# Residual bias and early MLP products by accumulating DMAs, and the last unit's gate bias on VectorE

**Trace summary.** The page is one execution under the profiler, slowest core; times in us unless marked ns, Lnnn a source line. Parts: engine busy times, 40 slices in busy tenths (PEclk is TensorE's granted clock), DMA queues, the critical chain, the costliest instruction groups (busy, mean ns, idle before and its releaser), DMA issues. The chain is left out here.

```text
span 186.7 us, 4046 instructions; the slowest of 8 cores (184.5 to 186.7 us)
## 1 busy us (share of the span) xinstructions
PE 166.4 (89%) x1610; PEld 126.7 (68%) x1610; DVE 153.1 (82%) x261; ACT 114.5 (61%) x231; POOL 34.2 (18%) x67
## 2 busy tenths in 40 slices
PE   7769896979898878899999689969999999999984
PEld 6536683657867447798657469936778789575972
DVE  2398999999999999799869999899992499994512
ACT  3319689989976438671986579886800879801000
POOL 2639693230000000720020004500200000000000
PEclk9999999999999999979999999999999999999999
DMA  4899991070000000490003011930301000000101
GB/s 109 214 279 298 287 332 21 4 116 4 0 0 0 4 0 0 61 164 7 0 10 52 2 56 18 160 54 0 56 0 42 18 4 4 0 0 0 61 0 56
DMA packets 9523, 11.62 MB, mean 62 GB/s; under 512 B 960, under 2 KB 8992, under 8 KB 9248
## 3 DMA queue, kind: packets, MB, share of 16 engines
q1 hardware_dynamic: 6240, 8.21, 15.1%
q0 software_dynamic: 3264, 3.15, 11.7%
HBM read 7.16 MB, written 1.05 MB: 44 GB/s over the span
## 5 line engine op out<-in xcount | busy, mean ns | idle before, releaser
L1331 DVE TENSOR_TENSOR z_buf<-start,rk 128x2048 f32<-128x2048 f32 x16 | 35.9, 2286 | 0.6 <-PE y_ps L635 0.5
L441 POOL DMA_DIRECT2D mixed<-xnT x12 | 14.9, 1765 | 88.4 <-DVE mixed L1208 88.4
L664 PE MATMUL ring<-fc_sb,y 128*128 128x256 f32 x128 | 29.5, 383 | 0.6 <-ACT y L992 0.6
L664 PEld LDWEIGHTS ring<-fc_sb,y 128*128 128x128 f32 x128 | 23.7, 190 | 5.3 <-issue 1.2
L635 PE MATMUL y_ps<-z_buf,gather 128*32 128x256 f32 x256 | 17.1, 385 | 3.8 <-DVE z_buf L1331 3.8
L471 PE MATMUL ring<-hT_hi,fc_hi 128*128 128x256 f32 x64 | 19.8, 310 | 0.0
L471 PE MATMUL ring<-hT_hi,fc_lo 128*128 128x256 f32 x64 | 18.6, 290 | 0.0
L471 PE MATMUL ring<-hT_lo,fc_hi 128*128 128x256 f32 x64 | 18.5, 290 | 0.0
L877 ACT ACTIVATE mixed<-ring,vec 128x256 f32<-128x256 f32 x40 | 15.7, 497 | 3.1 <-PE ring L511 1.9
L992 ACT ACTIVATE y<-ring,vec 128x256 f32<-128x256 f32 x32 | 13.2, 502 | 4.4 <-PE ring L471 4.4
L1208 DVE TENSOR_TENSOR mixed<-mixed,xx 128x512 f32<-128x512 f32 x20 | 13.2, 687 | 2.4 <-ACT mixed L877 2.4
(11 more groups left out here) (151 smaller groups left out, 360.0 us busy)
## 6 DMA issues: line engine op xcount, KB each, us to landing
mixed<-xnT POOLq DMA_DIRECT2D x12, 256.0 KB, 5.3
y<-fc_q SPq DMA_DIRECT2D x1, 1024.0 KB, 11.2
y<-fc_s SPq DMA_DIRECT2D x1, 1024.0 KB, 14.1
fc_sb<-fc_q SPq DMA_DIRECT2D x1, 1024.0 KB, 13.1
sc<-fc_s SPq DMA_DIRECT2D x1, 1024.0 KB, 12.7
out<-resid SPq DMA_DIRECT2D x3, 256.0 KB, 2.2
x_sb<-x SPq DMA_DIRECT2D x2, 256.0 KB, 4.0
x_sb<-x SPq DMA_DIRECT2D x1, 512.0 KB, 9.2
```

Source lines behind the costliest of these rows:

```text
L441: nc.gpsimd.dma_start(mixed[f][:, :, :], xnT[:, :, tok(n, 1)], accum_op=ALU.add).then_inc(mix_added[f], 16)
L664: last = nc.tensor.matmul(out, y1[q % 2][:, f, t * P:(t + 1) * P], fc2_sb[:, f], start=(f == 0), stop=(alone and f == FT - 1))
L1331: tt(z_of(u, g)[:, :, :, :], start[:, g * lanes:(g + 1) * lanes, 0:BLOCKS].unsqueeze(3).to_broadcast([P, lanes, BLOCKS, STEP]), rk[u % 2][ ...
```

**Starting point.**

- executions: 187.73, 188.66, 188.71 us; median 188.66
- profiled execution: 188.43 us, span 186.7 us on the slowest core (core 3)
- spans of the eight cores: 184.5 to 186.7 us
- busy share of the span: PE 89%, PEld 68%, DVE 82%, ACT 61%, POOL 18%
- PE clock granted: 1.000 in the mean on cores 1, 6 and 7, 0.991 on the other five
- DMA: 11.62 MB, 62 GB/s in the mean

**Computes.**

```python
yn = ((yg - mu) / jnp.sqrt(var + EPS)).reshape(Bc, Tc, C)   # group norm by head
yn = yn * ln_gamma + ln_beta
return yn * g @ W_o                                         # g: silu gate, 256x256 W_o
```

```python
y = jax.nn.silu(h.reshape(-1, H) @ w1 + fc1_bias)           # 256 -> 1024
z = y @ w2 + fc2_bias                                       # 1024 -> 256
return residual + 0.5 * z.reshape(residual.shape)
```

**Modification.**

1. On DVE, `residual` goes: the bias add (four of them, one per unit) and, for unit 0, the add of `early_sb`.
2. On POOL, `add_residual(u)` comes: it waits for ACT's part of `resid` and issues an accumulating DMA of 256 KB from `b2_sb` into it. For unit 0 POOL then waits until that DMA has landed, and issues a second accumulating DMA from `early_sb`. `add_residual(0)` and `add_residual(1)` stand ahead of the gate's `add_xn` of units 2 and 3; those of units 2 and 3 stand at the end.
3. `b2_sb` is stored twice side by side (one copy per token tile), with one more load on SP's queue, and ACT halves 512 columns instead of 256.
4. ACT's `residual(q)` moves in the loop from behind `second_norm(n)` to ahead of `values(n)`.
5. In the last unit PE no longer multiplies `gate_bias` by `wo`. DVE adds `gate_bias` to y, once per token tile, between `norm_last` and the product with `wo`, behind a wait for its own multiplication.

```diff
+            def add_residual(u):
+
+                pool.wait_ge(resid_part, u + 1)
+                if u == 0:
+                    pool.wait_ge(tail_ready, 1)
+                r = resid[u % 2][:, :, :]
+                nc.gpsimd.dma_start(r, b2_sb[:, :, :], accum_op=ALU.add
+                                    ).then_inc(resid_added[u % 2], 16)
+                if u == 0:
+                    pool.wait_ge(resid_added[0], 16)
+                    drained(pool, EARLY[-1], 0)
+                    nc.gpsimd.dma_start(r, early_sb[:, :, :], accum_op=ALU.add).then_inc(resid_added[u % 2], 16)
...
             for n in range(2, UNITS):
-                for f in MIX_ORDER:
+                for f in MIX_ORDER[:-1]:
                     add_xn(n, f)
+                add_residual(n - 2)
+                add_xn(n, G_)
+            for u in range(UNITS - 2, UNITS):
+                add_residual(u)
...
                 drained(pe, FCS[-1], u)
-                pe.wait_ge(gates_ready, 1)
                 mlp_products(final_ps[t][:, 0:C], u, t)
-                for c in range(CT):
-                    nc.tensor.matmul(final_ps[t][:, 0:C], gate_bias[:, c, t * P:(t + 1) * P], wo_sb[:, c],
-                                     start=False, stop=False)
...
-            activation(b2_sb[:], b2_sb[:], ACT.Copy, scale=0.5).then_inc(tail_ready, 1)
+            activation(b2_sb[:, :, :], b2_sb[:, :, :], ACT.Copy, scale=0.5).then_inc(tail_ready, 1)
...
                     early_mlp(1)
+                residual(q)
                 values(n)
...
                 second_norm(n)
-                residual(q)
                 gates(n)
...
-            def residual(u):
-                dve.wait_ge(resid_part, u + 1)
...
-                b2_in = tt(r, r, b2_sb[:, :].unsqueeze(1).to_broadcast([P, TT, C]), ALU.add)
...
-                    tt(r, r, early_sb[:, :, :], ALU.add).then_inc(resid_ready, 1)
-
             def add_out(q):
-                dve.wait_ge(resid_ready, q + 1)
+                dve.wait_ge(resid_added[q % 2], residual_adds(q) * 16)
...
-                tt(y, y, bank("rstd", u)[:, at].unsqueeze(1).to_broadcast([P, CT, P]), ALU.mult).then_inc(yg_ready, 1)
+                tt(y, y, bank("rstd", u)[:, at].unsqueeze(1).to_broadcast([P, CT, P]), ALU.mult).then_inc(scaled_last, 1)
+                dve.wait_ge(scaled_last, t + 1)
+                tt(y, y, gate_bias[:, :, at], ALU.add).then_inc(yg_ready, 1)
```

More of the change, by code:

```diff
@@ L102, with residual_adds @@
 DRAINED = {AT[tile]: tile for tile in AT}
+def residual_adds(u):
+    return u // 2 + (1 if u % 2 else 2)
 def after(name, u):
@@ L132, in time_mix_and_mlp @@
         fc2_sb = sb("fc2_sb", [P, FT, C])
-        b2_sb = sb("b2_sb", [P, C])
+        b2_sb = sb("b2_sb", [P, TT, C])
         ident = sb("ident", [P, P])
@@ L270, in time_mix_and_mlp @@
         resid_part = sem("resid_part")
-        resid_ready = sem("resid_ready")
-        b2_added = sem("b2_added")
+        resid_added = [sem(f"resid_added{a}") for a in range(2)]
         final_filled = sem("final_filled")
+        scaled_last = sem("scaled_last")
         final_added = sem("final_added")
@@ L386, in _ @@
                 sp.dma_start(sc2[:], spread(fc2_s.rearrange("a n -> (a n)"))).then_inc(fc2_loaded, 16)
-                sp.dma_start(b2_sb[:], spread(fc2_b)).then_inc(tail_loaded, 16)
+                for t in range(TT):
+                    sp.dma_start(b2_sb[:, t], spread(fc2_b)).then_inc(tail_loaded, 16)
             for u in range(UNITS - 2):
@@ L1054, in _ @@
             normalise(3)
-            act.wait_ge(tail_loaded, 32)
+            act.wait_ge(tail_loaded, 48)
             activation(wo_sb[:, :, :], wo_sb[:, :, :], ACT.Copy, scale=2.0)
-            activation(b2_sb[:], b2_sb[:], ACT.Copy, scale=0.5).then_inc(tail_ready, 1)
+            activation(b2_sb[:, :, :], b2_sb[:, :, :], ACT.Copy, scale=0.5).then_inc(tail_ready, 1)
             z(1)
@@ L1170, in scale_fc2 @@
                 nc.vector.scalar_tensor_tensor(fc2, fc2.bitcast(I32), -128.0, sc2[:], ALU.add, ALU.mult).then_inc(fc2_ready, 1)
-            def residual(u):
-                dve.wait_ge(resid_part, u + 1)
-                if u == 0:
-                    dve.wait_ge(tail_ready, 1)
-                r = resid[u % 2][:, :, :]
-                b2_in = tt(r, r, b2_sb[:, :].unsqueeze(1).to_broadcast([P, TT, C]), ALU.add)
-                if u > 0:
-                    b2_in.then_inc(resid_ready, 1)
-                else:
-                    b2_in.then_inc(b2_added, 1)
-                    dve.wait_ge(b2_added, 1)
-                    drained(dve, EARLY[-1], 0)
-                    tt(r, r, early_sb[:, :, :], ALU.add).then_inc(resid_ready, 1)
             def add_out(q):
-                dve.wait_ge(resid_ready, q + 1)
+                dve.wait_ge(resid_added[q % 2], residual_adds(q) * 16)
                 for t in range(TT):
@@ L1383, in final_out @@
                 u = UNITS - 1
-                dve.wait_ge(resid_ready, u + 1)
+                dve.wait_ge(resid_added[u % 2], residual_adds(u) * 16)
                 dve.wait_ge(final_filled, t + 1)
@@ L1488, in _ @@
             y_out(u, slice(CT // 2, CT))
-            residual(q)
-            residual(u)
             gate_last(u)
```

**Outcome.** Run time stayed within half a per cent, down by 0.32%.

The changed kernel takes 187.52 us (median of 20 runs, 186.96 to 187.77), the kernel before, on the same chip, 188.06 us (20 runs, 187.20 to 189.18). The ratio is 0.9968, with a 95% interval of 0.9953 to 0.9984: faster by 0.3%, or 0.5 to 0.6 us. The forecast was 1.27 us, 0.7%. The time lies in the range given, but the likeliest outcome, faster by over 0.5% (0.68), did not come about; the gain is within the 0.5% that the prediction held to be no clear change, to which it gave 0.27.

What follows compares the result with a forecast made beforehand. PE was taken to bound the kernel's end, and a chain over DVE and ACT s = 1. Saving 1.72 us on PE less 0.45 for the dependent add gave 1.27 us less, forecast 187.3 us, range 186.2 to 188.7.

Steps and rivals of the forecast that it cites:

- The two product groups: PE, last unit: dropping both groups of gate-bias products takes 1.72 us off ahead of the transposes.
- The dependent add: DVE, last unit: the gate-bias add behind its multiplication puts 0.45 us on the path; tile 1 costs nothing more.
- the dip's price: Rival, chance 0.09: behind PE's joined waits around 107 to 110 us the clock halves on a slow core, costing 1.5 us.
- The split: Sign on DVE in s = 1: the next split stays at the same distance from y_out, 3.26 us.
- PE's wait for the output tile: Sign in s = 1: this wait of 1.69 us at 107.06 shrinks to about 0.2, with a longer one behind it.
- No wait for resid_added on DVE: Sign: the forecast is wrong if DVE waits for resid_added, PE ahead of the gate's projection, or the transposes for ACT.
- ACT's moved step: ACT, ahead of values(2) and values(3): two ACTIVATEs of 0.98 us fit into idle time; zero, at most 0.1 us lost.
- The DMAs: POOL's accumulating DMAs: issued in 1.20 us, landing in 3.8 to 7.3 us, before DVE needs them; zero cost.
- the rival of a late gate input: Rival, chance 0.05: POOL's wait for the bias delays unit 2's gate input; 1.7 us lost, 189.0 us.
- DVE's adds that go: DVE, last unit, s = 1 and s = 2: removing the adds gains zero, at most a few tenths in s = 1.
- More comes off: Rival, chance 0.06: PE's earlier score products pull s = 1 forward by up to 1.45 us, giving 185.8 us.

Runs made afterwards that it cites:

- edit 5 by itself: The kernel before with only the last unit's gate bias moved from PE's products to an add on DVE: 187.10 us against 188.26, ratio 0.9927.
- edits 1 to 4 alone: The changed kernel with the last unit's gate bias put back on PE: 188.78 us against 188.26 for the kernel before, ratio 1.0039.
- the exchange: ACT's z(n) put ahead of squares(s): in the changed kernel 185.20 us, ratio 0.9819; in the kernel before 187.79 us, ratio 0.9984.

**Why the prediction was right and wrong.**

**Borne out, with their sizes.** The two product groups: 1.73 us against 1.72. The dependent add: 0.46 against 0.45, and tile 1, ready at 181.30 + 0.43 = 181.73 us, 0.74 after PE began on tile 0, costs nothing. On cores without a dip the change is worth 1.2 us, and edit 5 by itself 1.3, against 1.27; and the dip's price, 1.5 us in the rival, is what core 0 and core 3 paid at 110. The split stays 3.27 us behind y_out (3.26 said), and PE's wait for the output tile shrinks to 0.23 (0.2 said), with the rest moved ahead of the next unit's products. No wait for resid_added on DVE, none ahead of the gate's projection, none of the transposes for ACT. In the last unit the variance products start at 175.38, and the deviation that needs them ends at 177.67, 2.1 us before PE wants it. ACT's timeline on core 3:

```profile
177.25 0.42 ACT L993 ACTIVATE rstd_wide<-var_inv 128x256 f32<-128x256 f32 x1 [4.03 <-DVE var_inv L1352]
```

**ACT's moved step** fits, as said, in unit 2, where 0.36 us of wait are left ahead of the values, and just about in unit 3, where none is left. ACT's timeline on core 3, values(2) and values(3):

```profile
87.69 0.60 ACT L919 ACTIVATE v_sb<-ring 128x512 f32<-128x512 f32 x1 [0.36 <-PE ring L494]
...
122.20 0.60 ACT L919 ACTIVATE v_sb<-ring 128x512 f32<-128x512 f32 x1
```

**The DMAs** land a little sooner than estimated, and their issue is shorter. POOL's timeline on core 3, then the page's issues (size, median us to landing):

```profile
87.62 0.89 POOL L455 DMA_DIRECT2D resid<-b_sb  x1 [6.56 <-ACT resid L1025]
91.25 0.86 POOL L460 DMA_DIRECT2D resid<-early_sb  x1 [2.74 <-DMA resid<-b_sb]
94.79 1.20 POOL L447 DMA_DIRECT2D mixed<-xnT  x1 [2.68 <-DVE mixed L1213]
...
resid<-b_sb POOLq DMA_DIRECT2D x4, 256.0 KB, 3.4
resid<-early_sb POOLq DMA_DIRECT2D x1, 256.0 KB, 3.3
```

3.4 and 3.3 us to land against 3.8 estimated, 0.89 and 0.86 to issue against 1.20. `early_sb` lands at about 94.6 us, 9 ahead of DVE's use at 103.97. POOL is done issuing it at 92.1 and waits 2.68 us more for the gate input of unit 2, so that one is not held, and the rival of a late gate input did not occur. The row that the prediction set against that rival is misread: at 95.95 us before, when the DMA of 1.20 us was issued, DVE ran operations of three operands (L1370, L1378), not products of two tensors. Now DVE does run products of two tensors (`z_buf`, 84.05 to 92.95 us) beside both issues, and they took 0.89 and 0.86 us.

**The step that failed** is the costing of the moved wait in s = 1, in "DVE's adds that go": "Zero; at most a few tenths", since "the wait moves from one place to the next". In time that is so (2.24 and 2.23 us idle), but it is one wait of 2.00 us now, and the clock falls behind that one on some cores (4 of 16 in the profiles of the kernel after and of edits 1 to 4 alone), which it did on none of 16 behind 1.69 and 0.55 (before and edit 5 alone). Its price for the whole kernel was 0.4%, 0.5 to 0.7 us (edits 1 to 4 alone), about half of what edit 5 gives.

The mechanism stood among the rivals, with the right place, and with a sign of it to look for ("if the granted clock is below 1.0 anywhere after 107 us"). What was wrong there was the reasoning for its chance of 0.09. First, "the sum of both is the same" is no argument: two shorter waits with products between them are not one long wait. No row of before has a wait of 2 us there, so the trace could not exclude the fall, and the chance should have stayed open. The dips that the kernel before does have, at 78 us on five cores, follow waits of 1.79 us at 66, 0.97 at 71 and 0.59 at 75, so its own trace showed that a fall needs no wait of 2 us. Second, it was priced as all or nothing: 1.5 us, and then 188.8. A dip falls on a core now and then, and adds to the time only where it makes that core the slowest. With 13% of the cores at two dips and eight cores to a run, most runs have one (15 of 20), but such a core is only about 1.0 us longer than one with a single dip (185.8 against 184.8 us). So the rival comes in part nearly always rather than in full seldom, and its place was in the forecast as a term of some tenths.

**"More comes off"** (PE's earlier score products pull s = 1 forward by up to 1.45 us) did not come, for the reason that stood against it, the chain through ACT. The runs with the exchange bear that out: with it, taking the adds off DVE brings PE to the sixteen products 1.45 us sooner (30.89 against 32.34 us from the variance products), and cores without a dip end 1.55 us sooner.

**What to carry to other kernels.**

Relief on one engine pays only where the next wait doesn't stand on another one. Before relieving DVE, look at which engine ends its next wait; here two calls exchanged on ACT turned edits 1 to 4 from 0.5 to 0.7 us lost into 1.6 gained. When an edit moves a wait of TensorE next to another, read the joined length, not the sum, and give the clock's fall a share of the cores, with the time set by the slowest core. Where a wait can't be taken away, a few unread products in its place keep the clock (0 of 96 cores with two dips against 21 of 160), but taking it away is better (ratio 0.9819 against 0.9940). Filling the other waits too gave at most 0.3% more, and nothing at the start or with the exchange, where PE stood still at another place instead.

**What the runs showed of the hardware.**

- Behind one TensorE wait of 2.00 us the granted clock fell to its lower level on some cores (2 of 8 in each of the profiles of the kernel after and of edits 1 to 4 alone), and behind waits of 1.69 and 0.55 us on none of eight, before and with edit 5 alone. The same program in one execution does either from core to core: in the kernel after the wait is 1.99 to 2.00 us on all eight cores, and only cores 0 and 3 dipped behind it. A wait of that length is not needed: before, five cores dipped at 78 us behind waits of 1.79 us at 66, 0.97 at 71 and 0.59 at 75.
- A dip costs 1.5 us at 78 and at 110 us, where PE is busy nearly all the time, and 0.4 to 0.8 us at the start, read between fixed rows of one core in the kernel after.
- Added products can cost more than their own time: in two kernels PE stood for 0.3 to 0.8 us inside a run of like products at 116 to 118 us, on all eight cores of both, with no releaser in the profile, and in two others with such products it did not.
- Two dependent DVE operations of 256 columns start 0.45 us apart, independent ones 0.33 to 0.34, as the last multiplications and adds show (180.06, 180.51, 180.85, 181.30).
- In the last unit the reciprocal now waits 0.45 us for the operation ahead of it, which I had not expected; it lies ahead of a wait of 2.84 us for PE and costs nothing.
